# A new written order for TensorE's merged streams, without the unread matmuls among them

## The edit

The TensorE entry of `MERGED` is replaced. It takes the same number of pieces from every stream but one: 21 pieces of `f` are gone (825 pieces before, 804 after). The strings of ScalarE, VectorE and GpSimd are as they were, and so is all other code.

```diff
 MERGED = (
-    "P 3S P 3S P 3S P 4S P S P 4S P 12S 5x 2T 5S 3V 2T S 3V 5S 5V 2T 3V 5S T V 2S 3V T 7V T 2V T 7V 2T 6V T 7V 2T 5V "
-    "T 12V 10S b 3S 4b 20S 2T 3S b 3V S b 2T 2S 4b 4V S T 5S b 2V S b 2V T 2S 4V T 5V T b 3V 3b 3V T b T b V b 2V b V "
-    "b 2V T b 5V 2T 6V 2b 2V b T b 4V b 2T 2V b 13V 4b 3f b a 2f b 2a b 2a 6f b 6f 4b f b 3f 6a 12S a 2S a 8S a 2S 5a "
-    "S 4a 8S 4a S a 3S V a V 4S 3V S 4a 2V a V 6S a 18V a 10V O 10V a O 5a 18V 3S O 6S O 22S e 12S 5V 5S 33V O 3V O "
-    "23V r O r O 4r q 2r 2p 2A 3p 2B 2A 2p 2M B 2M 2A p B 2N 3M B 2A 2N B 2M 2N B M 2N 2A M B M 2N 3M 2A N 2B N 3M N "
-    "B 2A N 2M B 3N 2M 3N 2M 2B 2A N 2M 3N B M 2A N M B 2M 2A 2N 2B N 2M N 2M 2A N M 2B M 2N 2A N B 2M N M B N M 2N "
-    "2A 2M B 2M y N B 3N 2M 2A y 2N y M B M y 2N 2B 2M N y 2N 2M 2A 2N y B 2N 2M y B 2A 2M y B 2M B 4N 2M B 4N M y M "
-    "y 2M 4N",
+    "P 3S P 3S P 3S P 4S 2P 7S P x 10S 3x T S T 4S 4V S 2T 6V 3S 4V T S V S T 7S T 3V T 5V x 2T 11V 2T 9V 2T 9V 2T "
+    "12V 9S b 3S 4b 21S 2T 2S 3b T 2S 3V 3S 3b 5S T V T b 4V b V 3S 2T 10V b 2V T 2b 2V T 4V 3b T b 4V b V b V T V b "
+    "4V 2T 5V 2b T 3V 2b 7V b T V T b 10V 5b a b 2a b 2a 6b 5a 3S a 8S a 2S a 9S a 2S 5a S 4a 7S 2a S 2a S a 2S a S "
+    "4V 4S a V a S 3V 2a 2V a 6S 2V a 20V a O 8V O V a 7V 3a 6V 2a 10V 5S O 4S O 25S e 10S 4V S 3V 3S 32V O 2V O 23V "
+    "r O r O 4r q 2r p 2A 4p 2A 2B 2p 4M B p B 2A N M N 2M A N A 2B 2N 3M 2N B N 2A B 2M N M N M A N A 2B N 2M 2N B "
+    "2A 4M B 2N 2M 2N 2M 2N 2B 2A N 2M 3N B 2A B N 4M 2A B 3N B 2M A N A M N 2M 2B N M N 2A N B 2M 3N M B N M B 2A 2M "
+    "N y B 2M 3N 4M y N 2B y 2A 2N y N 2M y 3N M B M 2A 2N B y N 2M y 2A M B y B N 2M B M 2N 2M 3N M 3N B y M y 2M 4N",
     "P C 4P 2C 2P C 2P 2C P 3C P E C 3E x 2H C 2E C H P 2E H P C P 2H 3C P 2H 2E H E H 2E P 2H 3E 4H 5C b 4C b 2E C E "
```

## The program it belongs to

```python
x = x + _L0_xattn_ref(_layernorm(x), ctx, ctx, ...)   # scores 256x4096 per batch, softmax, times ctx
x = x + _L0_attn_ref(_layernorm(x), ...)              # linear attention, 64 heads, cumulative sums
x = x + _L0_ffn_ref(_layernorm(x), ...)               # 3 cycles of a four-layer coupling net
x = x + _L1_xattn_ref(_layernorm(x), ctx, ...)        # scores, softmax, times ctx, projected
x = x + _L1_attn_ref(_layernorm(x), ...)              # 16 heads of rank 64
x = x + _L1_ffn_ref(_layernorm(x), ...)               # attention over 2 positions, mixture of 8 experts
```

## The kernel as it stood

| | before |
|---|---|
| median of 3 runs | 510.64 us (509.96 to 511.84) |
| span of the profiled execution | 509.5 us |
| TensorE busy | 485.5 us (95%) |
| VectorE busy | 343.9 us (68%) |
| ScalarE busy | 271.6 us (53%) |
| GpSimd busy | 127.7 us (25%) |
| TensorE's share of the chain that ended last | 69% |

### Profiler output for the unedited kernel

How to read it: one execution, slowest core, us unless ns; L and a number is a source line. 1 busy time by engine, 2 the same in 40 slices (tenths; PEclk the granted TensorE clock), 3 DMA queues, 4 the chain that set the end, 5 groups by cost and what they waited for, 6 DMA issues and landing times.

```text
span 509.5 us, 9055 instructions
## 1 busy us (share of the span) xinstructions
PE 485.5 (95%) x3354; PEld 331.8 (65%) x3354; DVE 343.9 (68%) x846; ACT 271.6 (53%) x601; POOL 127.7 (25%) x107
## 2 busy tenths in 40 slices
PE   9999999999999998999999999999999998999992
PEld 7666565557665555456545588888888787874551
DVE  4664745897456957566376587877899788764335
ACT  3878761837842238880167257978976353312111
POOL 2872411110001001454046830322302021210003
PEclk9999999999999999999999999999999999989998
DMA  8994770000000100475658840313169004792001
GB/s 288 285 321 78 177 155 0 1 0 3 1 0 2 31 1 1 91 116 103 148 162 147 146 165 1 86 43 84 41 171 391 3 2 144 241 361 81 1 2 41
DMA packets 79003, 52.42 MB, mean 103 GB/s; under 512 B 52464, under 2 KB 74992, under 8 KB 78832
## 3 DMA queue, kind: packets, MB, share of 16 engines
q1 hardware_dynamic: 78528, 51.11, 37.4%
q10 hardware_dynamic: 432, 0.73, 0.5%
HBM read 38.73 MB, written 0.52 MB: 77 GB/s over the span
## 4 chain that ended last, share of the span: by engine, by line
PE 69%; DVE 13%; ACT 7%; DMA 4%; issue 3%; POOL 2%; SPq 0%; DVEq 0%; ACTq 0%; POOLq 0%
PE ps L663 10%; PE ps L829 8%; PE ps L811 8%; PE ps L697 6%; PE ps L699 3%; PE ps L1041 3%; PE ps L1070 3%; PE ps L796 3%; PE ps L680 3%; PE ps L783 2%; PE ps L731 2%; PE ps L488 2%; ACT arena L1207 2%; DMA ctx_tr<-in_ctx 2%; DMA pt<-arena 2%
## 5 line engine op out<-in xcount | busy, mean ns | idle before, releaser
L663 PE MATMUL ps<-ctx_tr,qtl 128*128 128x512 f16 x384 | 89.4, 379 | 0.5 <-ACT arena L1222 0.4
L1222 ACT ACTIVATE arena<-ps 128x512 f32<-128x512 f32 x64 | 37.8, 595 | 63.3 <-PE ps L663 62.1
L663 PEld LDWEIGHTS ps<-ctx_tr,qtl 128*128 128x128 f16 x384 | 36.7, 98 | 41.3 <-issue 2.2
L697 PE MATMUL ps<-ctx_nat,pt 128*128 128x512 f16 x152 | 52.0, 379 | 1.8 <-DVE pt L1752 1.1
L829 PE MATMUL ps<-arena,ctx_tr 128*128 128x256 f16 x384 | 47.9, 273 | 1.7 <-DVE ctx_tr L1925 1.6
L1438 POOL TENSOR_TENSOR rstd<-mv,small 128x2 f32<-128x2 f32 x13 | 9.3, 712 | 159.0 <-DVE mv L1583 155.7
L1476 POOL TENSOR_TENSOR arena<-arena 128x512 f16<-128x512 f32 x32 | 38.2, 1206 | 38.6 <-DVE arena L1761 38.6
L1207 ACT ACTIVATE arena<-arena,small 128x512 f32<-128x512 f32 x64 | 45.4, 713 | 3.8 <-DVE small L1747 3.7
L1738 DVE TENSOR_REDUCE mx<-arena 128x1 f32<-128x512 f32 x64 | 40.5, 676 | 3.3 <-ACT arena L1222 3.0
L829 PEld LDWEIGHTS ps<-arena,ctx_tr 128*128 128x128 f16 x384 | 36.5, 98 | 8.9 <-DVE ctx_tr L1925 2.7
L699 PE MATMUL ps<-ctx_nat,pt 128*128 128x256 f16 x152 | 41.4, 273 | 0.0
(11 more groups left out here) (351 smaller groups left out, 1019.3 us busy)
## 6 DMA issues: line engine op xcount, KB each, us to landing
ctx_nat<-in_w_e SPq DMA_DIRECT2D x8, 1024.0 KB, 11.3
ctx_tr<-in_w_e SPq DMA_DIRECT2D x6, 1024.0 KB, 12.0
work<-in_ctx SPq DMA_DIRECT2D x8, 512.0 KB, 6.5
ctx_tr<-in_ctx SPq DMA_DIRECT2D x8, 512.0 KB, 8.5
work<-in_w_vo SPq DMA_DIRECT2D x8, 512.0 KB, 3.9
ctx_nat<-in_w_l SPq DMA_DIRECT2D x4, 512.0 KB, 4.5
arena<-in_w_e SPq DMA_DIRECT2D x2, 1024.0 KB, 6.9
wts<-in_rows SPq DMA_DIRECT2D x1, 1024.0 KB, 6.8
```

What stands on the lines that cost most here:

```text
L663: mm = pe.matmul(ps[:, n % 2, :], qtl[:, qh, d, u * P:(u + 1) * P], CT[:, t0:t0 + KT, kh, d, :], start=(i == 0 and d == 0), stop=(i == 2 a ...
L697: pe.matmul(ps[:, acc, :], pt[:, 0, i * P:(i + 1) * P], CN[:, t].rearrange("p h d -> p (h d)"), start=(c == 0 and i == 0), stop=False, ski ...
L1222: act.activation(S[:, n % SRING, :], ps[:, n % 2, :], ACT.Copy).then_inc(s("score_copied"), 1)
```

## Expected

TensorE was taken to bound the kernel where the change acts; 510.6 us less 0.8 us (unread matmuls) and 1.2 us (order) gave 508.6 us, with a range of 504.8 to 512.2 us.

## Timing with the edit

The kernel needs nearly the same time, 0.43% more.

| | before | after |
|---|---|---|
| median of 20 runs each | 510.58 us | 512.61 us |
| lowest and highest | 507.25 to 512.50 us | 510.31 to 515.26 us |
| ratio after to before | | 1.0043 (95% interval 1.0028 to 1.0058) |
| span of the profiled execution | 509.5 us | 510.8 us |
| TensorE busy | 485.5 us | 484.1 us |

The changed kernel is slower by 0.43%, about 2.2 us. The prediction had 508.6 us as likeliest, and 512.2 us as the upper end of its range.

A forecast was written before the change was run, and what follows sets the result against it.

The forecast's parts named there:

- 0.8 of their 2.3 us: 21 unread matmuls hold TensorE for 2.3 us; removing them saves 0.8 us, the rest turns into waiting.
- the term for the order: Between 130 and 250 us, the new order recovers 1.2 us of TensorE's idle time.
- the 6.6 us: TensorE's idle time in four stretches between 130 and 250 us: 1.3, 1.3, 2.0 and 1.9 us.
- the full last part: Merged streams at 340 to 380 us: TensorE busy 40.00 of 40, so an order can only lose there.
- a rival: Later turns and scores stall ScalarE or VectorE, 2.0 us in one stretch, again in the last part: about 514 us; chance 0.18.
- The clock: TensorE's clock could fall without the unread matmuls; little weight, as it stays at 1.00 with idle of 2 us in 30.

The follow-up runs named there:

- the opening alone: Kernel before with only the first 127 pieces of TensorE's order (to about 72 us) new, unread matmuls kept: 510.87 us, 1.0008.
- the middle with 18 of the 21 unread matmuls gone: Kernel before with only TensorE's order from about 152 to 300 us new and 18 unread matmuls out: 510.35 us, 0.9980.
- the edit that moved it: First piece y put later, ScalarE's by five pieces, VectorE's by three: 513.22 us in the kernel before, 515.73 in the changed one, 516.34 with its pairs whole.

## Looking back

### Why the prediction was wrong

Main cause: the new written order costs TensorE about 3 us, and leaving out the unread matmuls gives back about 1 us. The changed kernel with the 21 unread matmuls put back, which has the new order and nothing else, took 513.33 us, 1.0051 of the kernel before (1.0033 to 1.0070), 2.6 us more. With only the last section of the merged streams (the low-rank block, 308 to 433 us) in the new order the kernel took 512.14 us, 1.0037 of the kernel before (1.0017 to 1.0058); with only that section taken back from the changed kernel it took 510.92 us, 1.0004. The stretch from 72 to 152 us alone made 1.0025 (1.0008 to 1.0043), the opening alone 1.0008 (0.9992 to 1.0023), the middle with 18 of the 21 unread matmuls gone 0.9980. Together that is +0.50%, where the change measured +0.43%; each of the four is uncertain by 0.2%, so that they add up is no proof by itself.

The unread matmuls. The prediction counted 0.8 of their 2.3 us as saved and the rest as turned into waiting. That was right in kind and too low in size: taken out alone they gave 0.9982 and, a second time, 0.9970 of the time, 0.9 and 1.5 us. In the traces only 0.2 us is regained where they stood, so there the 0.8 us were too many, and the larger part comes behind it, for the most part where TensorE waited for tiles turned by DMA. The prediction had no term for that, and why these tiles come earlier stays open.

The step that failed is the term for the order, 1.2 us of gain that came out as 2.6 us of loss: "Of the 6.6 us I count 1.2 us as recovered", with "Elsewhere pieces move by a few places within the same stages; the other engines keep their order, so most of their waits stay." Idle time between 130 and 250 us was read as what a better order could win, and places without idle time as neutral. The middle section, which holds most of that idle time, gained nothing by its order: without unread matmuls it took 509.57 us in the new order and 509.29 us in the old. And pieces that moved by two or three places brought costs elsewhere:

- In the low-rank block the old order always issues the two 64-row score pieces A as a pair; the new one splits three pairs by a piece of 128-row matmuls. Each beginning and each end of a run of A costs TensorE about 0.10 us, and at the three places the lag grows by 0.26, 0.26 and 0.21 us, 0.73 us of the 1.8 us that it grows over the block. A kernel with only this block new and its three pairs whole took 511.53 us, against 512.14 us with the pairs split. With all 15 later pairs of the kernel before split, the time was 516.39 us, 1.0109; 3.2 us of that are the splits in its trace, the rest longer waits.
- Another 0.6 us of that block's 1.8 us arise in its last 20 us, where the waits are longer (the longest, for VectorE, is 1.7 against 1.4 us), and the remaining 0.4 us in small steps ahead of them.
- From 83 to 113 us the new order puts less work ahead of two pieces of the linear attention, which then come 0.45 us late (with a wait for GpSimd) and 0.25 us late in the trace of the kernel with those 51 pieces alone new; it took 511.78 us, 1.0017 (1.0001 to 1.0032). With the whole stretch from 72 to 152 us new it is 0.16 and 0.53 us, the latter with a wait for VectorE.

The prediction had said that in the full last part "no order can win anything there and a bad one can only lose", which was true, but it put the loss only into a rival, with a chance of 0.18. That rival, other engines that keep their fixed order and leave TensorE waiting, is the larger part of what the traces show: about 1.3 us of waits and late starts behind VectorE and GpSimd against 0.7 us of TensorE's own changes of shape, for which the prediction had no term. Its price was too high: "about 514 us" (its terms, 510.6 and twice 2.0 us, add up to 514.6), where 512.61 us was measured. "Busy 40.00 of 40" was taken as TensorE at its pace; that stretch held 398 matmuls before and 388 after, about 0.4 us of work less when they are counted by kind.

The clock. That it could fall where the unread matmuls were gone was given little weight, rightly: the granted clock is 1.00 from 130 to 250 us in every trace. Nor does the clock explain the loss. Executions of before fall into those with a mean granted clock of 0.994 or more (24 of 140, mean 509.10 us) and the rest (mean 510.96 us); those of after into 10 and 10, with 511.81 and 513.51 us. Within each group after is 2.5 to 2.7 us slower, and its larger share of high-clock executions hides about 0.6 us of that.

What stays open. Writing the three pairs whole in the changed kernel takes 0.73 us out of the low-rank block and took nothing off the time (513.27 us). Part of that is chance: 3 of its 12 executions had the high mean clock against 10 of 20 of the changed kernel, and within each group it is 0.2 us faster, still less than 0.7 us. Its trace shows a stall of 1.3 us behind ScalarE's wait for a load, which two of the seven traces with the new low-rank order and that load's wait in its old place have (1.2 and 1.4 us). Whether that wait is paid in most executions of the new order wasn't settled, since the edit that moved it cost 2.6 us and more in itself. The 0.4 us of small steps in the low-rank block are not traced to a cause, and neither is a cost of the opening, which measured 0.4 us alone and may be nothing.

### What to carry to other kernels

Where an engine is at 100%, compare the start of one and the same instruction, or count instructions by kind, for a busy column can't show what a change of matmul shape costs. Keep matmuls of one row count together: here each extra run of 64-row matmuls cost 0.21 to 0.26 us. Judge an order section by section with states that both orders pass through, and by timed runs, since one trace put 1.7 us of loss into the opening, which alone measured 0.4 us. And test a filler that nothing reads by taking it out alone: it stood in waits, and was still the only part of this change that paid. Last, idle time of an engine is no sign that an order can win it back: ask which engine each wait is for, and whether that engine will be earlier.

### What the runs showed of the hardware

Matmuls of 128x256 in f16 follow each other every 109 ns at a clock of 1.00. The Trainium skill, "TensorE: Matmul & The Clock Gate", section on the back-to-back issue gap, gives N / 2.4 + 2.5 ns for the gap of a single matmul, which is 109 ns for 256 columns; the traces agree.

Not expected: two matmuls on 64 rows, one on each half of the rows, start within 4 ns of each other, and the next two 106 ns later. The first of them starts 205 ns after a 128-row matmul of 256 columns, 0.10 us later than the pace, at all 16 beginnings in the low-rank block before and at 17 of the 19 after. A 128-row matmul starts 0.20 us after the last of them, again 0.10 us later than the pace, at all 16 ends before and all 19 after. No row shows a wait there. The Trainium skill, "TensorEngine Tiling (Array Packing)", section Key Properties, says that changing the tiling mode drains TensorE. The traces fit that, though no run tells a drain from another cost of the change, and they put the price of a round trip at 0.21 to 0.26 us, with what the next matmuls lose.
